# Reordering the maxima products, the query products and VectorE's query work in a fused attention and feed-forward kernel

## The chip, the cores and the metric

The kernel runs on all eight cores of one Trainium2 chip. Every core computes 256 of the 2048 tokens and holds all keys and values; the cores exchange nothing. The metric is the device time of the slowest core, in microseconds, as the median of several runs.

## The reference, cut to what matters

One layer, post-norm, on x of shape (2048, 128):

```
c_q  = x @ W_DQ + b_DQ          c_kv = x @ W_DKV + b_DKV            # 32 wide
q    = [c_q @ W_UQ + b_UQ, c_q @ W_QR + b_QR]    per head 128 + 32, 8 heads
k    = [c_kv @ W_UK + b_UK, x @ W_KR + b_KR]     per head 128 + 32
v    = c_kv @ W_UV + b_UV
attn = softmax(q k^T / sqrt(160));  o = attn @ v;  a = o @ W_O + b_O
x1   = layernorm(x + a)
y    = (silu(x1 @ Wg^T) * (x1 @ Wu^T)) @ Wd^T     # integer weights / 127, hidden 384
out  = layernorm(x1 + y)
```

## The kernel before, in words

The weights that lift the latents to heads are folded into the queries, so the keys of all heads are one tensor of 64 features by 2048 keys. A head's scores are computed transposed (keys on the partitions, 256 tokens along the free axis), in 4 steps of 512 keys; 8 heads make 32 steps, numbered g = 4*hd + s with s from 0 to 3.

Precision is kept by splitting: each score tile is two products, one of the high part of the keys with both parts of the query (`q_hl`, L750), one of the low part of the keys with the high part of the query (`q_hm`, L751). Row 65 of `q_hm` carries each token's shift, the maximum of its scores, so that the exponential cannot overflow. The exact maximum needs the scores once more, token-wise: 8 "maxima products" per head (`piece(n)`, L714, 128 tokens by 512 keys each, in the two halves of `mscore`), which VectorE reduces (`maximum(n)`, L472). A maxima product waits until the product two before it has been reduced. `pieces_at[g]` says which products stand in step g: pairs that run one head ahead, so that the last pair of the next head stands in s = 0. In s = 1 VectorE joins a head's maxima (`head_maxima`, L477), forms the shifts (`shifts`, L484), and SyncE moves them by DMA into `q_hm` (L264), where the scores of the next head wait for them.

The other instructions of a step:

- TensorE: `scores(g + 1)`, eight matmuls into one of two score buffers, which must wait for the exponential of step g - 1; in s = 3 the query product of head hd + 3 (`queries`, L657) into `misc`; in s = 0 the projection of head hd - 2 (`project_context`, L822) and the contraction of head hd - 1 with the values (`contract`, L759 and L766).
- ScalarE: the exponential of the step (L438), after a query product two copies of it (L378, L381), and one copy of a contraction (L418).
- VectorE: besides the maxima, the low part of the query (`queries_lo`, L491, of `misc`), the copy of its high part into `q_hm` (`queries_hi`, L496), the addition of the projected context into the residual (L519).
- GpSimd: two additions per step that fold a step's exponentials for the denominator (L341, L350).

The order is written by hand: each engine has one instruction queue, filled by a loop over the steps. TensorE's projection in s = 0 waits for the low part of head hd + 2 (it overwrites `misc`). In step 4 VectorE adds the output bias into the residual (L573), behind a product that spreads the bias (L690), and the first contraction waits for it.

Of the kernel before, what the change touches and what calls it, by code (L numbers as in the profile page):

```python
# [16 lines left out]
def attention_ffn(nc, x, xT, latw, qw, wqr, vw, ffw, out):  # L17
# [10 lines left out]
    HEADS, R = wqr.shape[1], wqr.shape[2]  # L28
# [36 lines left out]
    PRE = (2, 4, 6, 8)  # L65
    pieces_at = [[n for n in range(HP + sum(counts[:g]), HP + sum(counts[:g + 1])) if n < PIECES] for g in range(NG)]

    Q_EARLY = 3
    PROJECT_STEP, SHIFT_STEP, ROW_STEP, QUERY_STEP = 0, 1, 2, 3

    WFFN_AT, WHI_AT = STEPS + 1, 2 * STEPS + 1

    def queries_in(g):

        hd, s = STEP[g]
        return hd + Q_EARLY if s == QUERY_STEP and hd + Q_EARLY < HEADS else None

    ctx = ExitStack()
    with ctx:
# [386 lines left out]
        def _(dve):  # L466
            def maximum(n):
                hd, k = divmod(n, HP)
                c, t = divmod(k, TT)

                dve.wait_ge(piece_ok, n + 1)
                nc.vector.reduce_max(mx_part[:, hd * TT + t, c:c + 1], bank(4 + n % 2), AX.X).then_inc(piece_max, 1)  # L472
# [14 lines left out]
            def queries_lo(hd):  # L487


                dve.wait_ge(qhh_ok, queries_due(hd))  # L490
                nc.vector.tensor_tensor(q_hl[FEAT:P, head_cols(hd)], query_ps(hd)[FEAT:P, :], q_hh[FEAT:P, head_cols(hd)],  # L491
                                        ALU.subtract).then_inc(qlo_ok, 1)

            def queries_hi(hd):

                nc.vector.tensor_copy(q_hm[0:FEAT, head_cols(hd)], q_hh[0:FEAT, head_cols(hd)]).then_inc(qhm_ok, 1)  # L496
# [60 lines left out]
            for g, (hd, s) in enumerate(STEP):  # L557
                if g == 0:
                    for n in pieces_at[0][:PRE[0]]:
                        maximum(n)  # L560
                    queries_lo(1)
                    for n in pieces_at[0][PRE[0]:PRE[2]]:
                        maximum(n)
                    queries_lo(2)
                if g == 2:

                    dve.wait_ge(bias_ps, 1)
                    nc.vector.tensor_tensor(bias_sb[:, :], bias_out, bo_sb, ALU.add).then_inc(bias_ok, 1)
                if g == STEPS:

                    dve.wait_ge(bias_ps, 2)
                    dve.wait_ge(in_res, 16)
                    nc.vector.tensor_tensor(resid[:, :, :], bias_out.unsqueeze(1).to_broadcast([P, TT, D]), resid[:, :, :],  # L573
                                            ALU.add).then_inc(resid_ok, 1)
                if queries_in(g) is not None:
                    queries_lo(queries_in(g))
                if s == ROW_STEP and hd and hd + Q_EARLY - 1 < HEADS:
                    queries_hi(hd + Q_EARLY - 1)
                pieces = pieces_at[g][PRE[2] if g == 0 else 0:]
                if s == SHIFT_STEP and hd + 1 < HEADS:  # L580

                    later = [n for n in pieces if n >= (hd + 2) * HP]
                    for n in pieces[:len(pieces) - len(later)]:
                        maximum(n)
                    head_maxima(hd + 1)
                    shifts(hd + 1)
                    for n in later:
                        maximum(n)
                else:
                    for n in pieces:  # L590
                        maximum(n)
                if s == PROJECT_STEP and hd > 1:
                    denominators(hd - 2)
                    add_context(hd - 2)
# [44 lines left out]
        def _(pe):  # L639
# [254 lines left out]
                piece(n)  # L894

            for g, (hd, s) in enumerate(STEP):
                first = s == 1
                if queries_in(g) is not None:

                    if hd > 1:  # L900
                        pe.wait_ge(added, (hd - 1) * TT)
                    pe.wait_ge(qlo_ok, hd + Q_EARLY)
                    if hd:
                        pe.wait_ge(qhi_late, hd)

                    pe.wait_ge(parts_in, 4 * 16)
                    queries(queries_in(g))
                if g == 1:

                    pe.wait_ge(wvo_ok, 2)  # L910
                    output_bias()
                if first:
                    for n in pieces_at[g]:
                        piece(n)
                if g and g + 1 < NG:
                    scores(g + 1)
                if g == 3:
                    spread_bias()
                if not first:
                    for n in pieces_at[g][PRE[3] if g == 0 else 0:]:  # L920
                        piece(n)
                if s == PROJECT_STEP and hd > 1:

                    pe.wait_ge(qlo_ok, min(hd + Q_EARLY, HEADS))
                    pe.wait_ge(qhi_late, min(hd, HEADS - Q_EARLY))
                    project_context(hd - 2)
                if s == PROJECT_STEP and hd:
                    if hd == 1:

                        pe.wait_ge(resid_ok, 1)  # L930
                    contract(hd - 1)
# [86 lines left out]
```

## Time and profile before

| | |
|---|---|
| Median of 3 runs | 109.36 us (109.32 to 109.56) |
| The profiled execution's own time | 109.74 us |
| Its span, slowest core | 108.0 us |
| Spans of the eight cores | 106.7 to 108.0 us |
| Granted TensorE clock, slowest core | 0.999 |
| Busy: TensorE matmul | 98.9 us (92%) |
| Busy: GpSimd | 73.2 us (68%) |
| Busy: VectorE | 66.3 us (61%) |
| Busy: ScalarE | 54.7 us (51%) |

Busy time of matmuls counts overlapping instructions and modelled ends, so 92% does not mean that TensorE streams all the time; where it waits has to be read from the gaps in front of its weight loads (engine "PEld" in the rows).

### The profile page before, as it was taken

To read this page: it belongs to the slowest core of one execution; us is meant where nothing else is said; L and a number is where in the kernel's file an instruction comes from. 1 tells how busy PE (TensorE), PEld (TensorE's weight loads), DVE (VectorE), ACT (ScalarE), POOL (GpSimd) and SP (SyncE) were. 2 spreads that over 40 slices of the span, in tenths; PEclk is the share of its full clock that TensorE was granted. 3 is DMA by queue.
4 is the path that set the end of the run, shared out by engine and by line. 5 is a ranking of instruction groups with operands and counts; after the bars stand their busy time and mean duration, and the time that the engine had idled before them with its cause. 6 is when DMAs were issued, how large, how long until landed. Compare 5 with 4: busy or idle time off the path is not lost.

```text
span 108.0 us, 2320 instructions; the slowest of 8 cores (106.7 to 108.0 us)
## 1 busy us (share of the span) xinstructions
PE 98.9 (92%) x867; PEld 70.8 (66%) x867; DVE 66.3 (61%) x157; ACT 54.7 (51%) x81; POOL 73.2 (68%) x86
## 2 busy tenths in 40 slices
PE   6969999999989999999999999999999999997920
PEld 2334536865885787597688669759877869562910
DVE  5201969387779669569957956975882020955551
ACT  3235672762575397267249427715734847911400
POOL 2027359809999969959977996996899899302020
PEclk9999999999999999999999999999999999999999
DMA  2999800010000000000000000000000000000001
GB/s 51 199 268 305 285 15 6 0 31 0 0 6 0 0 0 6 3 1 0 3 7 3 0 0 1 0 6 1 0 0 6 0 0 0 6 0 0 0 3 49
DMA packets 5983, 3.41 MB, mean 32 GB/s; under 512 B 4273, under 2 KB 5011, under 8 KB 5972
## 3 DMA queue, kind: packets, MB, share of 16 engines
q1 hardware_dynamic: 5784, 2.96, 11.6%
q10 hardware_dynamic: 188, 0.30, 0.9%
q8 instruction: 7, 0.11, 0.4%
q14 instruction: 4, 0.03, 0.1%
HBM read 2.88 MB, written 0.13 MB: 28 GB/s over the span
## 4 chain that ended last, share of the span: by engine, by line
PE 70%; DMA 9%; issue 7%; DVE 7%; SPq 1%; POOLq 1%; POOL 1%; DVEq 0%
PE mscore L714 16%; PE ctx_ps L759 14%; PE score L750 13%; PE score L751 13%; DMA xT_sb<-in_xT 5%; DVE mx_part L472 4%; DMA q_hm<-shift 4%; PE score L650 3%; PE misc L822 3%; PE ctx_ps L672 2%; PE misc L657 2%; PE score L664 1%; SPq L264 1%; PE mscore L766 1%; DVE shift L484 1%
## 5 line engine op out<-in xcount | busy, mean ns | idle before, releaser
L472 DVE TENSOR_REDUCE mx_part<-mscore 128x1 f32<-128x512 f32 x64 | 41.2, 686 | 16.0 <-PE mscore L714 15.4
L341 POOL TENSOR_TENSOR p_half<-p_f 128x512 f32<-128x512 f32 x30 | 38.4, 1281 | 5.3 <-ACT p_f L438 5.3
L438 ACT ACTIVATE p_f<-score 128x1024 f32<-128x1024 f32 x32 | 32.2, 1026 | 14.4 <-PE score L751 13.6
L750 PE MATMUL score<-q_hl,k_hi 128*128 128x256 f32 x128 | 32.4, 288 | 0.5 <-DMA q_hm<-shift 0.5
L751 PE MATMUL score<-q_hm,k_lo 65*128 65x256 f32 x128 | 31.8, 284 | 0.0
L750 PEld LDWEIGHTS score<-q_hl,k_hi 128*128 128x128 f32 x128 | 24.4, 191 | 2.5 <-DMA q_hm<-shift 1.0
L714 PE MATMUL mscore<-k_hi,q_hh 128*128 128x512 f32 x64 | 25.0, 440 | 1.0
L751 PEld LDWEIGHTS score<-q_hm,k_lo 65*128 65x128 f32 x128 | 24.4, 191 | 0.6
L350 POOL TENSOR_TENSOR p_fold<-p_half 128x256 f32<-128x256 f32 x30 | 22.3, 743 | 2.4
L759 PE MATMUL ctx_ps<-p_f,vals 128*32 128x256 f32 x256 | 18.9, 382 | 0.0
L714 PEld LDWEIGHTS mscore<-k_hi,q_hh 128*128 128x128 f32 x64 | 11.0, 189 | 9.3 <-issue 8.6
L759 PEld LDWEIGHTS ctx_ps<-p_f,vals 128*32 128x32 f32 x256 | 9.3, 109 | 6.3 <-DVE resid L573 0.2
L766 PE MATMUL ctx_ps<-p_fold,ones 128*32 128x256 f32 x56 | 13.2, 379 | 0.0
L418 ACT COPY ctx_sb<-ctx_ps 128x512 f32<-128x512 f32 x7 | 4.1, 587 | 15.3 <-PE ctx_ps L766 15.3
L360 POOL TENSOR_TENSOR rstd<-veps,mhalf 128x2 f32<-128x2 f32 x2 | 1.4, 700 | 10.8 <-DVE veps L534 10.8
L642 PE MATMUL mscore<-busy_w 128*128 128x512 bf16 x22 | 7.2, 495 | 1.1 <-DVE per_row L542 1.1
L491 DVE TENSOR_TENSOR q_hl<-misc,q_hh 64x256 fp32r<-64x256 f32 x8 | 3.4, 428 | 7.1 <-ACT q_hh L378 6.9
L298 POOL TENSOR_TENSOR k_lo<-k_f,k_hi 64x512 fp32r<-64x512 f32 x4 | 5.0, 1270 | 3.0 <-ACT k_f L373 3.0
L766 PEld LDWEIGHTS ctx_ps<-p_fold,ones 128*32 128x32 f32 x56 | 6.2, 110 | 0.0
L642 PEld LDWEIGHTS mscore<-busy_w 128*128 128x128 bf16 x22 | 2.5, 120 | 4.6 <-issue 2.5
L519 DVE SCALAR_TENSOR_TENSOR resid<-misc,rden,resid 128x128 f32<-128x128 f32 x14 | 4.3, 347 | 1.5 <-PE misc L822 1.3
L650 PE MATMUL score<-xT_sb,latw_sb 128*128 128x512 f32 x8 | 4.4, 631 | 0.0
(108 smaller groups left out, 89.7 us busy)
## 6 DMA issues: line engine op xcount, KB each, us to landing
xT_sb<-in_xT SPq DMA_DIRECT2D x4, 256.0 KB, 6.5
vw_sb<-in_vw SPq DMA_DIRECT2D x1, 708.0 KB, 8.9
wint<-in_ffw SPq DMA_DIRECT2D x1, 576.0 KB, 10.3
qw_sb<-in_qw ACTq DMA_DIRECT2D x1, 264.0 KB, 3.2
q_hm<-shift SPq DMA_DIRECT2D x14, 0.5 KB, 2.0
den<-ctx_sb SPq DMA_DIRECT2D x14, 0.5 KB, 2.0
resid<-in_x SPq DMA_DIRECT2D x1, 128.0 KB, 8.9
out<-resid SPq DMA_DIRECT2D x2, 64.0 KB, 1.6
```

Of the source, the lines that this page charges most:

```text
L298: nc.gpsimd.tensor_tensor(k_lo1[0:FEAT, chunk(c)], k_f[:, chunk(c)], k_hi2[0:FEAT, chunk(c)], ALU.subtract).then_inc(klo_ok, 1)
L341: nc.gpsimd.tensor_tensor(p_half[g % 4][:, :], p_f[g % NP][:, 0:2 * T], p_f[g % NP][:, 2 * T:4 * T], ALU.add).then_inc(half_ok, 1)
L350: nc.gpsimd.tensor_tensor(p_fold[g % NF][:, :], p_half[g % 4][:, 0:T], p_half[g % 4][:, T:2 * T], ALU.add).then_inc(fold_ok, 1)
L438: nc.scalar.activation(p_f[g % NP][:, :], score[g % 2][:, :], ACT.Exp, scale=SCALE).then_inc(pf_ok, 1)
L472: nc.vector.reduce_max(mx_part[:, hd * TT + t, c:c + 1], bank(4 + n % 2), AX.X).then_inc(piece_max, 1)
L642: nc.tensor.matmul(dst, busy_w[:, :], busy_w[:, 0:1].to_broadcast([P, CH]), start=True, stop=True)
L650: nc.tensor.matmul(bank(c), wk_sb, xT_sb[:, chunk(c)], start=True, stop=True).then_inc(k_ps, 1)
L714: nc.tensor.matmul(bank(4 + n % 2), q_hh[:, tile * P:(tile + 1) * P], k_hi2[:, chunk(c)], start=True, stop=True).then_inc(piece_ok, 1)
L750: nc.tensor.matmul(o, k_hi2[:, kt], q_hl[:, head_cols(hd)], start=True, stop=False)
L751: last = nc.tensor.matmul(o, k_lo1[:, kt], q_hm[:, head_cols(hd)], start=False, stop=True)
L759: return nc.tensor.matmul(ctx_ps[q * R:(q + 1) * R, 0:T], vals[:, kt, :], p_f[g % NP][:, a * T:(a + 1) * T], start=(kt < VG - 1 or kt == K ...
L766: return nc.tensor.matmul(sums_ps(STEP[g][0]), ones[:, :], p_fold[g % NF][:, :], start=(s == 0), stop=(s == STEPS - 1), skip_group_check=True)
```

## The change

In TensorE's loop the maxima products of a step now always stand in front of the scores; before, that was so in s = 1 only. The query product moves from s = 3 to s = 2. On VectorE the low part of a query moves from the step of the query product to two steps later, which is s = 0 of the next head, in front of that step's maxima. The copy into `q_hm` moves from s = 2, in front of the maxima, to s = 3, behind them. ScalarE's copies of a query follow the query product to s = 2.

```diff
-    PROJECT_STEP, SHIFT_STEP, ROW_STEP, QUERY_STEP = 0, 1, 2, 3
+    PROJECT_STEP, SHIFT_STEP, ROW_STEP, QUERY_STEP = 0, 1, 3, 2
...
-                if queries_in(g) is not None:
-                    queries_lo(queries_in(g))
-                if s == ROW_STEP and hd and hd + Q_EARLY - 1 < HEADS:
-                    queries_hi(hd + Q_EARLY - 1)
+                if g > 1 and queries_in(g - 2) is not None:
+                    queries_lo(queries_in(g - 2))
                 pieces = pieces_at[g][PRE[2] if g == 0 else 0:]
...
                 else:
                     for n in pieces:
                         maximum(n)
+                if s == ROW_STEP and hd and hd + Q_EARLY - 1 < HEADS:
+                    queries_hi(hd + Q_EARLY - 1)
...
-                first = s == 1
                 if queries_in(g) is not None:
...
-                if first:
-                    for n in pieces_at[g]:
-                        piece(n)
+                for n in pieces_at[g][PRE[3] if g == 0 else 0:]:
+                    piece(n)
                 if g and g + 1 < NG:
                     scores(g + 1)
                 if g == 3:
                     spread_bias()
-                if not first:
-                    for n in pieces_at[g][PRE[3] if g == 0 else 0:]:
-                        piece(n)
```

## Rows read from the trace of the kernel before

**Rows 1.** The page, part 4: shares of the span in the chain that ended last.

```profile
PE 70%; DMA 9%; issue 7%; DVE 7%; SPq 1%; POOLq 1%; POOL 1%; DVEq 0%
```

**Rows 2.** Waits: who waited for whom, us in total, times, longest.

```profile
PEld mscore L714 <- issue: 8.6, 26, 0.5
```

**Rows 3.** Windows: stretch, its length, busy us by engine, granted clock, DMA.

```profile
54.38:63.67 9.29, 9.17 (x89) 7.19 (x85) 7.08 (x16) 5.14 (x7) 7.95 (x9) 1.00 0.03 1
...
72.95:81.90 8.95, 8.93 (x89) 7.00 (x85) 6.55 (x15) 4.62 (x5) 7.61 (x8) 1.00 0.04 2
```

**Rows 4.** Timeline of TensorE's weight loads, steps 13 to 16: start, length, instruction, idle before.

```profile
54.38 0.30 PEld L714 LDWEIGHTS mscore<-k_hi,q_hh 128*128 128x128 f32 x2 [0.41 <-issue]
...
58.72 0.19 PEld L714 LDWEIGHTS mscore<-k_hi,q_hh 128*128 128x128 f32 x1 [0.21 <-issue]
...
59.90 0.19 PEld L714 LDWEIGHTS mscore<-k_hi,q_hh 128*128 128x128 f32 x1
```

**Rows 5.** Timeline of VectorE, the same steps.

```profile
54.92 1.29 DVE L472 TENSOR_REDUCE mx_part<-mscore 128x1 f32<-128x512 f32 x2 [1.07 <-PE mscore L714]
56.13 0.28 DVE L496 CAST q_hm<-q_hh 64x256 fp32r<-64x256 f32 x1
57.32 1.29 DVE L472 TENSOR_REDUCE mx_part<-mscore 128x1 f32<-128x512 f32 x2 [0.91 <-PE mscore L714]
58.64 0.43 DVE L491 TENSOR_TENSOR q_hl<-misc,q_hh 64x256 fp32r<-64x256 f32 x1
59.10 2.64 DVE L472 TENSOR_REDUCE mx_part<-mscore 128x1 f32<-128x512 f32 x4
```

**Rows 6.** Timeline of TensorE: projections (J) of three heads, one with its weight load.

```profile
60.84 0.60 PE L822 MATMUL misc<-wvo,ctx_sb 128*128 128x128 f32 x4
...
79.07 0.61 PE L822 MATMUL misc<-wvo,ctx_sb 128*128 128x128 f32 x4
...
86.21 0.53 PEld L822 LDWEIGHTS misc<-wvo,ctx_sb 128*128 128x128 f32 x4
...
86.33 0.61 PE L822 MATMUL misc<-wvo,ctx_sb 128*128 128x128 f32 x4
```

**Rows 7.** Timelines of VectorE and TensorE and the chain, steps 1 to 4.

```profile
27.18 1.28 DVE L472 TENSOR_REDUCE mx_part<-mscore 128x1 f32<-128x512 f32 x2
28.37 0.28 DVE L568 TENSOR_TENSOR bias_sb<-ctx_ps,vw_sb 128x128 f32<-128x128 f32 x1
...
29.96 0.39 PE L750 MATMUL score<-q_hl,k_hi 128*128 128x256 f32 x1 [0.27 <-DMA q_hm<-shift]
...
31.19 0.22 PE ctx_ps L690 x2
...
33.00 0.42 DVE L573 TENSOR_TENSOR resid<-ctx_ps,resid 128x256 f32<-128x256 f32 x1
...
33.52 0.85 PE L759 MATMUL ctx_ps<-p_f,vals 128*32 128x256 f32 x11
```

**Rows 8.** Timelines of ScalarE and TensorE in front of step 28's scores.

```profile
83.16 1.98 ACT L438 ACTIVATE p_f<-score 128x1024 f32<-128x1024 f32 x2 [0.51 <-PE score L751]
...
84.33 0.36 PE L750 MATMUL score<-q_hl,k_hi 128*128 128x256 f32 x1 [0.25 <-DMA q_hm<-shift]
```

**Rows 9.** Timeline of GpSimd, step 15's addition.

```profile
59.29 1.28 POOL L341 TENSOR_TENSOR p_half<-p_f 128x512 f32<-128x512 f32 x1
```

**Rows 10.** Timelines of GpSimd and VectorE at the end; two lines' durations, min/median/max.

```profile
91.78 1.06 POOL L350 TENSOR_TENSOR p_fold<-p_half 128x256 f32<-128x256 f32 x1
...
92.29 0.84 DVE L607 TENSOR_TENSOR p_fold<-p_half 128x256 f32<-128x256 f32 x1
...
L607 DVE TENSOR_TENSOR p_fold<-p_half x2: 425/630/836, 92.3 to 93.8; 128x256 f32<-128x256 f32 x2
...
L496 DVE CAST q_hm<-q_hh x5: 275/275/277, 37.6 to 74.7; 64x256 fp32r<-64x256 f32 x5
```

**Rows 11.** The page, part 2: GB/s moved in 40 slices of 2.7 us.

```profile
GB/s 51 199 268 305 285 15 6 0 31 0 0 6 0 0 0 6 3 1 0 3 7 3 0 0 1 0 6 1 0 0 6 0 0 0 6 0 0 0 3 49
```

## The prediction

> **What bounds the kernel now.** I read the page's chain of waits first: the matrix products alone are 70% of it, spread over the maxima products (L714), the two score products (L750, L751) and the context products (L759) [rows 1]. So TensorE's one queue in program order is the kernel, and what counts is where it stands still. The table of waits puts the largest stop in front of the weight loads of the maxima products, 8.6 us in 26 times, with no releaser named [rows 2]. The windows then give the price of one head: 9.29 us with a query product in it, 8.95 us in the last head that still has maxima products, all at full granted clock [rows 3].
>
> The timelines explain the stop. P(g) is the pair of maxima products of step g, S(g) its eight score matmuls as issued for the step named, Q the query product, J and C the projection and the contraction of an older head. A maxima product may load only when VectorE has reduced the product two before it, so the second of each pair waits for the second maximum of the pair before. Times from the load of P(13), 54.38 [rows 4]: its first maximum starts 0.54 later and the pair of maxima takes 1.29, so it ends at +1.83 [rows 5]. The pair of P(14) starts at 57.32 and ends at 58.61; the load that waits for it is at 58.72 [rows 4, 5]. A hand-over from VectorE to TensorE thus costs 0.11. From that load over the eight score matmuls to the next pair's load is 1.18 (58.72 to 59.90) [rows 4]. The order of a head before is P(13) S(14) S(15) P(14) Q S(16) P(15) S(17) P(16) J C: two handovers come so close behind each other that TensorE stops, at P(15) and P(16), and the second is made worse by the low part of the query (L491, 0.43 us), for which VectorE is not done when the first product of P(15) is there: that pair starts at 59.10 only [rows 5].
>
> **The change, part by part.** Nothing is added or removed: the same 64 maxima products, 128+128 score matmuls, 5 late queries, 8 low parts. All that changes is order. The new order of a head is P(13) S(14) Q P(14) S(15) P(15) S(16) P(16) S(17) J C.
>
> *A head with a query (four: steps 5 to 8, 9 to 12, 13 to 16, 17 to 20).* Loads counted from P(13)'s. P(14)'s second product waits for +1.83, so it loads at +1.94. P(15) loads 1.18 later, +3.12. Its maxima start 0.54 after the load, as P(13)'s did: +3.66, end +4.95. P(16)'s second product loads at +5.06, S(17) lies behind it, and the next load, J's, comes at +6.24. J's first matmul follows its load by 0.12 when score matmuls stand in front of it (86.21 to 86.33), so +6.36 [rows 6]. Before, J's first matmul is at 60.84, +6.46 [rows 6]. From J to the next P nothing changes (60.84 to 63.67, 2.83 us) [rows 3, 6]. Gain 0.10; the same sum by the matmuls' own starts gives 0.06 to 0.08, so I take 0.08, four times: 0.32. It is small because there are now three hand-overs with one score block each between them, where before there were two; what is won is the low part's delay.
>
> *The last head with maxima (steps 21 to 24).* It has no query and no low part, so before had little to lose: its first load at 72.95 [rows 3], J's matmul at 79.07 [rows 6], +6.12. The new order is bound by the same hand-overs, +6.36 or, with the rounding just taken off, +6.38. Loss 0.26.
>
> *The start (steps 1 to 4).* Products P(1) and S(2) stay. Their maxima run 27.18 to 28.46 [rows 7]. New: Q, then P(2), whose second product loads at 28.46 + 0.11 = 28.57; S(3); P(3) loads at 28.57 + 1.18 = 29.75. VectorE has the bias addition first (28.37 to 28.65 [rows 7]), so P(2)'s maxima end 1.29 behind 28.67, at 29.96, and P(3)'s second loads at 30.07, then S(4). Before, S(4) could not start until 29.96, when the row of shifts had come by DMA [rows 7]; that wait is now covered by P(3). S(4)'s last matmul is at 30.07 + 1.18 = 31.25; 0.12 later the bias product takes 0.22 [rows 7], P(4)'s pair follows at 31.59, where P(3)'s maxima (29.75 + 0.54 + 1.29 = 31.58) are just ready, and S(5) at 32.05 takes a further 0.96 (1.18 less the second maxima product's 0.22). The contraction C(0) can begin at about 33.05. Before it began at 33.52, behind a residual addition that VectorE did at 33.00 [rows 7]; in the new order that addition goes ahead of the maxima, at about 31.9 to 32.3, and no longer gates. Gain 0.47.
>
> *The moved vector work.* The low part now runs two steps later, behind a copy (L496, 0.28 [rows 5]) at +4.87 to +5.15 and thus, with its own 0.43, until +5.6. J waits for it and loads at +6.24: cover 0.5; without cover it would cost what sticks out. The maxima of P(16) come after it, end near +6.9, and are needed by P(17) at +9.2: hidden behind J and C. ScalarE's two query copies move one step ahead with Q, between the exponentials of steps 14 and 15. It is busy 5.14 of 9.29 us, 0.5 more than in the head without a query (4.62) [rows 3], and S(15) is done only at about +3.4, so those 0.5 are hidden; uncovered they would delay one exponential by as much. No DMA is added; rows of shifts are issued as early as before or earlier.
>
> *The end.* With the last maxima 0.4 us earlier relative to J, the last row of shifts goes out earlier too. It gives nothing: S(28) starts at 84.33 with the row named as releaser, yet the exponential of step 26, whose score buffer it takes, is the first of two that take 1.98 from 83.16, so it ends near 84.18, and a hand-over behind that is the same load time [rows 8]. The stall on the DMA goes and the exponential is late next.
>
> Sum: 0.47 + 0.32 - 0.26 = 0.53 us off. The profiled execution takes 109.74 with a span of 108.0; it becomes 109.21. It stands 0.38 above the median 109.36, so the median becomes 108.83, which I round to 108.85. The bounds of the terms: head 0 to 0.12 each, last head -0.30 to -0.15, start 0.2 (only the DMA wait covered) to 0.55. Together a gain of 0.88 at most and a loss of 0.1 at most, 108.5 to 109.45.
>
> **A port that two engines share.** In the last steps a fold of VectorE (L607) starts at 92.29 while GpSimd's fold runs until 92.84 (91.78 + 1.06), and takes 0.84 instead of 0.425 [rows 10]: it stood still until 0.13 before GpSimd ended, and ran whole after that. The copy L496 moves behind P(15)'s maxima. The five copies are all at 275 to 277 ns [rows 10], but each starts when GpSimd is about to fall idle. In the new order the copy starts at 3.66 + 1.21 = +4.87 (1.21 as 54.92 to 56.13 [rows 5]), and GpSimd starts its 1.28 us addition of step 15 at 59.29, +4.91 [rows 9]. This is a tie within 0.04 us. If VectorE is first, GpSimd waits about 0.1 us, in front of about 1 us of idle: nothing. If GpSimd is first, the copy stands until 0.13 before +6.19, ends at +6.34, the low part ends at +6.79, and J loads at +6.90 instead of +6.24: I take 0.65 us each head. The copy's 256 elements in 276 ns, against 425 for the fold's 256, say that it reads two at a time and so can meet this block at all.
>
> The Trainium skill ("SBUF — State Buffer", Who interferes with whom) says that fp32 copies within SBUF take the port pair shared with GpSimd exclusively, that whoever issues first has it for the whole instruction and the other fully blocks. By that rule the price above is all or nothing, 108.85 or 111.5. The fold's row agrees with the rule.
>
> **The rivals.** (1) GpSimd wins the tie. For it: the lead of VectorE is smaller than the rounding of my sum. Against it: the sum has VectorE first, and if GpSimd does not slow while both want the port (a fair share in place of a block), 1.28 us would cost the copy at most its own 0.28. Price: four times 0.65, and an estimated 0.1 in the last head, where P(24)'s maxima and with them the last row of shifts come some 1.2 us later and take the place of the exponential in front of S(28): -0.53 + 2.60 + 0.1 = +2.17, 111.5. It becomes slower than before from the first lost tie of the four (+0.12), clearly from the second (+0.77, 110.1). (2) The hand-overs cost more than the head's rows show, so the four heads gain nothing and the last loses 0.3, against 0.2 to 0.47 from the start: 109.2 to 109.45, no change. For it: three waits in place of two. Against: every piece of the new chain stands in a row. (3) Q in step 2 waits for its weights' DMA, issued near 21 us. In the traffic row the ninth slice (21.6 to 24.3) carries 31 GB/s, those behind it none [rows 11], so the transfer is over by 24.3 and Q wants it at 27.9. Were it not, up to 1.4 us would be lost, +0.9, 110.2. (4) The change gives more: C(0) and the heads at the upper bounds, 108.5.
>
> **How the numbers follow.** A measurement of this kernel can tell about 0.2% from no change, 0.22 us. Forecast (VectorE first, sum as above, 108.5 to 109.14, (4) included): 0.60. (2), 109.14 to 109.58: 0.13. (1): 0.22, of which all ties lost 0.14 and one to three lost 0.08. (3) and other unnamed effects: 0.05. Faster 0.61 (0.01 from unnamed gains), same 0.13, slower 0.26. The likeliest case alone has 108.5 to 109.1. For 8 in 10 the range must go into rival (1), to two lost ties: 108.5 to 110.2, leaving out the lost-all case and a little on either side.
>
> **What would show it.** After: the copy L496 at 276 ns in all five places, or at 1.4 us (rival 1); J's first matmul 6.36 to 6.38 after P's first load in every head with maxima; the context products' first row near 33.05 with no wait on the residual; no DMA wait before S(4) and S(28), but one of about the same size on the exponential of step 26; the wait of L714's loads spread over three places a head. The forecast is wrong if L491's end comes later than +6.1, or if the period of a head is over 9.29.

## The result and the profile after

The kernel after takes 109.08 us in the median (20 runs) against 109.53 of the kernel before in the same rounds. The ratio is 0.9957 with an interval of 0.9940 to 0.9973, so 0.47 us less (0.30 to 0.66). Executions in which cores of one die ran at a lower granted clock are left out of all ratios and means. The forecast was 0.53 less; its median of 108.85 stood on a median before of 109.36, measured ahead of these rounds. The profiled execution took 109.46 us with a span of 107.7; its slowest core is core 5, that of the rows of before is core 7, and in before core 5's span was 107.7 too. Spans of single cores differ by up to 2 us inside one execution, mostly through the loads at the start, and are too coarse for half a microsecond.

So besides the times I use a distance inside one core: from the first joining of maxima on VectorE (L477) to the last denominators (the reciprocal out of `score` near 95.8 us, L503), cut at the first maxima of P(1), P(5), P(9), P(13), P(17) and P(21). In the kernels of before and after the eight cores agree on it to 0.07 us. Each column is the length of one stretch, in us; the fourth to the eighth are the four heads with a query in them and the last stretch.

```
kernel                 to P(1)  start  5>9   9>13  13>17  17>21  21>end   total
before                 10.02    9.17   9.28  9.28  9.29   9.28   22.58    78.91
after                  10.03    8.75   9.20  9.20  9.20   9.20   22.86    78.44
difference             +0.01   -0.42  -0.08 -0.08 -0.09  -0.08   +0.28    -0.47
forecast                       -0.47  -0.08 -0.08 -0.08  -0.08   +0.26    -0.53
```

("start" is P(1) to P(5). The column "to P(1)" hardly differs from kernel to kernel and is left out from here on.)

The profile of after answers the groups of before one by one. First the shares by engine of the page's chain of waits, which answer [rows 1]:

```profile
PE 78%; issue 7%; DMA 6%; DVE 4%; ACT 1%; POOLq 1%; POOL 1%; SPq 0%; DVEq 0%
```

And the line of the waits that answers [rows 2] (us in total, times, longest):

```profile
PEld mscore L714 <- issue: 8.9, 31, 0.5
```

The share of the matrix products in the chain rose from 70% to 78% and VectorE's and the DMAs' fell from 7 and 9% to 4 and 6%, yet the stops in front of the maxima products did not shrink: 8.9 us in 31 times. The gain is in their sizes and places. The windows, from P(13)'s load to P(17)'s and from P(21)'s to the next head's S(25), the columns as in [rows 3]:

```profile
53.98:63.18 9.20, 9.20 (x89) 7.15 (x85) 7.07 (x16) 5.21 (x7) 8.08 (x9) 1.00 0.04 3
72.38:81.61 9.23, 9.12 (x89) 7.06 (x85) 6.49 (x15) 4.69 (x5) 8.11 (x9) 1.00 0.04 2
```

A head with a query went from 9.29 to 9.20, the last from 8.95 to 9.23. The order now costs the same with and without a query. The timeline of the weight loads of one such head:

```profile
53.98 0.30 PEld L714 LDWEIGHTS mscore<-k_hi,q_hh 128*128 128x128 f32 x2 [0.41 <-issue]
...
55.39 0.19 PEld L657 LDWEIGHTS misc<-cq_parts,wq_parts 98*128 98x128 f32 x1
55.51 0.19 PEld L714 LDWEIGHTS mscore<-k_hi,q_hh 128*128 128x128 f32 x1
55.92 0.19 PEld L714 LDWEIGHTS mscore<-k_hi,q_hh 128*128 128x128 f32 x1 [0.22 <-issue]
...
57.10 0.19 PEld L714 LDWEIGHTS mscore<-k_hi,q_hh 128*128 128x128 f32 x1
57.47 0.19 PEld L714 LDWEIGHTS mscore<-k_hi,q_hh 128*128 128x128 f32 x1 [0.18 <-issue]
...
58.65 0.19 PEld L714 LDWEIGHTS mscore<-k_hi,q_hh 128*128 128x128 f32 x1
59.05 0.19 PEld L714 LDWEIGHTS mscore<-k_hi,q_hh 128*128 128x128 f32 x1 [0.21 <-issue]
```

TensorE's matmuls there, the first of the projection:

```profile
60.35 0.61 PE L822 MATMUL misc<-wvo,ctx_sb 128*128 128x128 f32 x4
```

The three hand-overs of the forecast are the three stops of about 0.2 us in front of the second products: +1.94, +3.49 and +5.07 from the first load, where the forecast has +1.94 and +5.06 for the two that it names. The projection's first matmul is at +6.37. The middle one, where the second product of P(15) waits for the maxima of P(14), is not in the sum, and costs nothing more, as the maxima of P(15) begin behind it as the sum has them. VectorE at the same place:

```profile
54.52 1.29 DVE L472 TENSOR_REDUCE mx_part<-mscore 128x1 f32<-128x512 f32 x2 [1.42 <-PE mscore L714]
56.06 1.29 DVE L472 TENSOR_REDUCE mx_part<-mscore 128x1 f32<-128x512 f32 x2 [0.25 <-PE mscore L714]
57.65 1.29 DVE L472 TENSOR_REDUCE mx_part<-mscore 128x1 f32<-128x512 f32 x2 [0.29 <-PE mscore L714]
58.85 0.27 DVE L496 CAST q_hm<-q_hh 64x256 fp32r<-64x256 f32 x1
59.16 0.43 DVE L491 TENSOR_TENSOR q_hl<-misc,q_hh 64x256 fp32r<-64x256 f32 x1
```

GpSimd at the same place, and then the durations of line L496 (ns, min/median/max):

```profile
58.87 1.42 POOL L341 TENSOR_TENSOR p_half<-p_f 128x512 f32<-128x512 f32 x1
```

```profile
L496 DVE CAST q_hm<-q_hh x5: 274/274/278, 40.4 to 77.3; 64x256 fp32r<-64x256 f32 x5
```

The copy L496 starts at +4.87, to the hundredth where the forecast put it, and GpSimd's addition 0.02 behind it. VectorE won the tie: the copy takes its whole 0.27, GpSimd's addition 1.42 in place of the 1.28 of [rows 9], and nobody waits for that. All five copies of this core went so. On one other core the fifth copy, the one behind P(23) in the last head, was lost. VectorE on core 2, then GpSimd:

```profile
75.80 1.44 DVE L496 CAST q_hm<-q_hh 64x256 fp32r<-64x256 f32 x1
```

```profile
75.80 1.29 POOL L341 TENSOR_TENSOR p_half<-p_f 128x512 f32<-128x512 f32 x1
```

No low part stands behind that copy, and the core's total is that of the others. On core 5 the low part L491 ends at +5.61 with the projection's load at +6.25.

At the start, VectorE's maxima (it had 27.18 for the first pair in [rows 7], here 27.36, both cores' clocks counted from their own start):

```profile
28.55 0.28 DVE L568 TENSOR_TENSOR bias_sb<-ctx_ps,vw_sb 128x128 f32<-128x128 f32 x1
28.75 1.28 DVE L472 TENSOR_REDUCE mx_part<-mscore 128x1 f32<-128x512 f32 x2
30.48 1.29 DVE L472 TENSOR_REDUCE mx_part<-mscore 128x1 f32<-128x512 f32 x2 [0.45 <-PE mscore L714]
31.89 0.42 DVE L573 TENSOR_TENSOR resid<-ctx_ps,resid 128x256 f32<-128x256 f32 x1
```

On TensorE the first contraction begins right behind S(5), with no wait on the residual:

```profile
33.07 0.28 PE L751 MATMUL score<-q_hm,k_lo 65*128 65x256 f32 x1
33.28 0.64 PE L759 MATMUL ctx_ps<-p_f,vals 128*32 128x256 f32 x8
```

Taking off the 0.18 between the cores, C(0) is at 33.10 against 33.52 before and the forecast's 33.05. The end, where [rows 8] had the DMA as releaser in front of S(28), in the chain of waits:

```profile
82.87 1.04 ACT p_f L438
83.91 0.14 issue
84.04 0.36 PE score L750
```

Now the exponential of step 26 releases it, after a stop of 0.43 in front of its weight load, as predicted.

### The profile page after: what moved, and what is told of

It reads as the page before. It is cut to its first block, busy times and chain, and to the rows that moved or that the text cites. A ratio compares the mean times of both kernels' runs of the same rounds, so it can differ in the third digit from the quotient of the medians.

```text
span 107.7 us, 2320 instructions; the slowest of 8 cores (106.1 to 107.7 us)
## 1 busy us (share of the span) xinstructions
PE 99.1 (92%) x867; PEld 70.8 (66%) x867; DVE 66.2 (62%) x157; ACT 55.2 (51%) x81; POOL 73.9 (69%) x86
## 4 chain that ended last, share of the span: by engine, by line
PE 78%; issue 7%; DMA 6%; DVE 4%; ACT 1%; POOLq 1%; POOL 1%; SPq 0%; DVEq 0%
PE mscore L714 18%; PE ctx_ps L759 17%; PE score L750 14%; PE score L751 14%; DMA xT_sb<-in_xT 6%; PE score L650 3%; PE misc L822 3%; DVE mx_part L472 2%; PE ctx_ps L672 2%; PE misc L657 2%; PE score L664 1%; ACT p_f L438 1%; PE mscore L766 1%; POOLq L79 1%; POOL rstd L360 1%
## 5 line engine op out<-in xcount | busy, mean ns | idle before, releaser
L341 POOL TENSOR_TENSOR p_half<-p_f 128x512 f32<-128x512 f32 x30 | 39.1, 1304 | 4.1 <-ACT p_f L438 4.1
L438 ACT ACTIVATE p_f<-score 128x1024 f32<-128x1024 f32 x32 | 32.7, 1027 | 18.0 <-PE score L751 17.6
L714 PE MATMUL mscore<-k_hi,q_hh 128*128 128x512 f32 x64 | 25.5, 447 | 0.6
L491 DVE TENSOR_TENSOR q_hl<-misc,q_hh 64x256 fp32r<-64x256 f32 x8 | 3.4, 427 | 7.3 <-ACT q_hh L378 7.1
L314 POOL COPY wq<-wqr_sb 33x256 f32<-33x256 f32 x2 | 0.7, 391 | 5.5 <-DMA wqr_sb<-in_wqr 5.5
```

Of the source, the lines that this page charges most:

```text
L341: nc.gpsimd.tensor_tensor(p_half[g % 4][:, :], p_f[g % NP][:, 0:2 * T], p_f[g % NP][:, 2 * T:4 * T], ALU.add).then_inc(half_ok, 1)
L438: nc.scalar.activation(p_f[g % NP][:, :], score[g % 2][:, :], ACT.Exp, scale=SCALE).then_inc(pf_ok, 1)
L714: nc.tensor.matmul(bank(4 + n % 2), q_hh[:, tile * P:(tile + 1) * P], k_hi2[:, chunk(c)], start=True, stop=True).then_inc(piece_ok, 1)
```

## The experiments

All are timed beside the kernel before on the same chip (109.67 to 109.77). "Total" and the stretches are those of the table above.

**1. The start alone.** The kernel before, with the new order in steps 2 to 4 only and the first query product in step 2:

```diff
-        return hd + Q_EARLY if s == QUERY_STEP and hd + Q_EARLY < HEADS else None
+        return hd + Q_EARLY if s == (QUERY_STEP if hd else 2) and hd + Q_EARLY < HEADS else None
...
-                if queries_in(g) is not None:
+                if g == STEPS:
+                    queries_lo(Q_EARLY)
+                if hd and queries_in(g) is not None:
                     queries_lo(queries_in(g))
...
-                first = s == 1
+                first = s == 1 or 1 < g < 5
```

> Only the start is changed (steps 1 to 4: maxima products first, query product in step 2, its low part in step 4); from step 5 on the order is the one before. Theory (the sum of the trace: start 0.42, heads 4 x 0.08, last head -0.28): 0.42 us faster than before, the next pair's load after the first contraction 0.42 earlier and nothing after that. Rival (the gain is the low part's delay that goes in every head): at most 0.1 faster.

Measured: ratio 0.998 (0.9956 to 1.0004). Start 8.76, all else as before, total 78.48, 0.43 less. By the traces the start's whole gain is its own and does not depend on the heads; the timed ratio alone, 0.22 us less with an interval that takes in zero, would not show it.

**2. The heads alone.** The kernel after, with the old order in steps 2 to 4:

```diff
-        return hd + Q_EARLY if s == QUERY_STEP and hd + Q_EARLY < HEADS else None
+        return hd + Q_EARLY if s == (QUERY_STEP if hd else 3) and hd + Q_EARLY < HEADS else None
...
-                if g > 1 and queries_in(g - 2) is not None:
+                if g == 3:
+                    queries_lo(Q_EARLY)
+                elif g > 5 and queries_in(g - 2) is not None:
                     queries_lo(queries_in(g - 2))
...
-                for n in pieces_at[g][PRE[3] if g == 0 else 0:]:
-                    piece(n)
+                first = g > 4 or g < 2
+                if first:
+                    for n in pieces_at[g][PRE[3] if g == 0 else 0:]:
+                        piece(n)
...
+                if not first:
+                    for n in pieces_at[g]:
+                        piece(n)
```

> The start (steps 2 to 4) has the order before, everything from step 5 on the new one. Theory: four heads give 0.33 and the last takes 0.28, so 0.05 faster, that is the same. Rival (the heads make the gain): 0.3 to 0.5 faster.

Measured: ratio 0.9999 (0.9985 to 1.0013). Start 9.16, heads 9.20, end 22.85, total 78.86, 0.05 less. The new order of the heads, which is most of the diff, brings nothing by itself: four times 0.08 is paid back in the last head. By the traces experiments 1 and 2 add up to after's 0.47 (0.43 + 0.05).

**3. The old order in the last head.** The kernel after, with the maxima products behind the scores in steps 22 to 24:

```diff
-                for n in pieces_at[g][PRE[3] if g == 0 else 0:]:
-                    piece(n)
+                first = not 21 < g < 25
+                if first:
+                    for n in pieces_at[g][PRE[3] if g == 0 else 0:]:
+                        piece(n)
...
+                if not first:
+                    for n in pieces_at[g]:
+                        piece(n)
```

> The changed kernel, with the scores in front of the maxima products again in steps 22 to 24 alone. Its last head then costs 6.12 instead of 6.38 from the first load to the projection. But the copy into q_hm, behind the maxima of step 23, would start at about +5.6, in the middle of GpSimd's addition (+4.9 to +6.2). If a copy is blocked until GpSimd's instruction ends (block): the copy takes about 0.74 us in place of 0.28, the maxima of step 24 and the last row of shifts come 0.3 later, the DMA is last in front of step 28's scores again and takes 0.27 back: the time of the changed kernel. If the two only share (no block): 0.28 faster than the changed kernel, 0.75 faster than before.

Measured: ratio 0.9944 (0.9924 to 0.9965). The end takes 22.62 to 22.69, total 78.25: 0.19 less than after: neither the 0.28 of a port that is shared nor the nothing that I had put on the block. The block itself is there. VectorE on core 3:

```profile
77.56 0.75 DVE L496 CAST q_hm<-q_hh 64x256 fp32r<-64x256 f32 x1
78.24 1.27 DVE L472 TENSOR_REDUCE mx_part<-mscore 128x1 f32<-128x512 f32 x2
```

GpSimd on the same core:

```profile
76.89 1.28 POOL L341 TENSOR_TENSOR p_half<-p_f 128x512 f32<-128x512 f32 x1
```

The copy falls into the middle of GpSimd's addition and ends 0.14 behind its end (78.31 against 78.17), so it ran whole from 0.14 before that end. What the block then costs is less than I had it: the maxima of P(24) follow 0.47 late, and S(28) waits for the row of shifts again (see below), but that leaves only 0.04 to 0.11 of loss against before's end of 22.58. As a timed ratio, experiment 3 isn't told apart from after (0.9957). The first matmul of S(28) on core 3:

```profile
83.49 0.39 PE L750 MATMUL score<-q_hl,k_hi 128*128 128x256 f32 x1 [0.36 <-DMA q_hm<-shift]
```

**4. The same with the copy in a gap.** Experiment 3, and the copy of `q_hm` moved back to s = 2 in front of the maxima, where GpSimd was expected idle:

```diff
-    PROJECT_STEP, SHIFT_STEP, ROW_STEP, QUERY_STEP = 0, 1, 3, 2
+    PROJECT_STEP, SHIFT_STEP, ROW_STEP, QUERY_STEP = 0, 1, 2, 2
...
                     queries_lo(queries_in(g - 2))
+                if s == ROW_STEP and hd and hd + Q_EARLY - 1 < HEADS:
+                    queries_hi(hd + Q_EARLY - 1)
...
-                if s == ROW_STEP and hd and hd + Q_EARLY - 1 < HEADS:
-                    queries_hi(hd + Q_EARLY - 1)
```

> As the one before it, and the copy moved to step 2 of each head in front of the maxima, where GpSimd is idle. Both theories: the copy at 0.28 us everywhere, GpSimd's addition of the fourth step at 1.28 instead of 1.41, and 0.28 us faster than the changed kernel, 0.75 faster than before. If it is no faster than the changed kernel, the loss of the last head is not the three hand-overs.

Measured: ratio 0.9944 (0.9924 to 0.9965). The end is 22.58, before's own figure: the last 0.28 is got back whole. But the first head takes 9.33 (9.33 to 9.43 over the cores), 0.13 more, total 78.31 (up to 78.40). On core 3 the first copy has found GpSimd's fold, which runs from 37.31 to 38.05. VectorE, then GpSimd:

```profile
37.48 0.71 DVE L496 CAST q_hm<-q_hh 64x256 fp32r<-64x256 f32 x1
```

```profile
37.31 0.74 POOL L350 TENSOR_TENSOR p_fold<-p_half 128x256 f32<-128x256 f32 x1
```

The other four copies take 0.27 to 0.30. In experiment 1, which has its copy in the same place, the first one takes 0.69 to 0.73 as well, without a cost. The gap that the kernel before had there closes in the first head once the start is 0.4 us shorter. That the blocked copy is what costs the 0.13 here is argued: the maxima of P(6) come behind it, and on core 3 the second product of P(7) stands for 0.41 where after has 0.18 in the same place of a head.

**5. The copy later by one short instruction.** The kernel after with a reduction of 0.15 us, whose result nobody reads, in front of the copy:

```diff
+                    nc.vector.reduce_max(idle[:, :], mx_part[:, head_tiles(0), :], AX.X)
                     queries_hi(hd + Q_EARLY - 1)
```

> The changed kernel with one small reduction (about 0.16 us, result unused) in front of the copy on VectorE in each head, so that the copy starts about 0.15 us behind the start of GpSimd's addition instead of 0.02 in front of it. Block: the copy takes 1.2 to 1.4 us in all five heads, the low part and the projection that waits for it come 0.65 late in four of them, 2.6 to 2.8 us slower than the changed kernel, about 111.7. Sharing: the copy takes 0.3 to 0.55, and the time is that of the changed kernel, since the projection has 0.5 us of cover.

Measured: 111.60 us, ratio 1.0169 (1.0123 to 1.0215). On core 1 VectorE, GpSimd, the projection's weight load, and the durations of the five copies (ns):

```profile
50.08 0.15 DVE L592 TENSOR_REDUCE idle<-mx_part 128x2 f32<-128x8 f32 x1
50.15 1.39 DVE L497 CAST q_hm<-q_hh 64x256 fp32r<-64x256 f32 x1
51.57 0.43 DVE L492 TENSOR_TENSOR q_hl<-misc,q_hh 64x256 fp32r<-64x256 f32 x1
```

```profile
50.10 1.28 POOL L342 TENSOR_TENSOR p_half<-p_f 128x512 f32<-128x512 f32 x1
51.46 0.72 POOL L351 TENSOR_TENSOR p_fold<-p_half 128x256 f32<-128x256 f32 x1
```

```profile
52.05 0.41 PEld L824 LDWEIGHTS misc<-wvo,ctx_sb 128*128 128x128 f32 x3 [0.52 <-DVE q_hl L492]
```

```profile
L497 DVE CAST q_hm<-q_hh x5: 1380/1386/1403, 40.4 to 79.5; 64x256 fp32r<-64x256 f32 x5
```

The copy starts 0.05 behind GpSimd and is lost: 1.39 us, all five times. The projection, whose load the forecast's rival put at +6.90 when the tie is lost, comes at +6.85 (52.05 less 45.20, the load of P(9)) and names the low part as its releaser. Each of the four heads takes 9.79, 0.59 more than after; the total is 80.77, 2.33 more, less than the 2.6 to 2.8 expected. Each head costs 0.59 in place of 0.65, and the lost copy of the last head costs nothing (the end takes 22.86, as in after). This is the case of rival 1 of the forecast. The Trainium skill ("SBUF — State Buffer", Who interferes with whom) has it that a copy in VectorE's two-port mode and GpSimd lock each other out for the whole instruction and that the order of issue decides. The rows above and those of after agree, but for the last 0.13 us: the copy ends 0.16 behind GpSimd's end (51.54 against 51.38), where a whole one takes 0.28. A swing of 0.07 us in the order (from 0.02 ahead to 0.05 behind) made 2.3 us of time. The same section says that a VectorE instruction with at most one input in SBUF, outside the two-port modes, does not contend with GpSimd; the low part L492 (one input in PSUM) ran in 0.43 beside GpSimd's fold at 51.46, as it does alone.

**6. The low part at once.** The kernel after with the low part in the step of its query product, in front of the step's maxima:

```diff
-                if g > 1 and queries_in(g - 2) is not None:
-                    queries_lo(queries_in(g - 2))
+                if queries_in(g) is not None:
+                    queries_lo(queries_in(g))
```

> The changed kernel with the low part of the query in the query product's own step, in front of its maxima, as the kernel before had it. VectorE then waits for ScalarE, whose copy ends at about +3.0, before it can reduce the pair of that step: the maxima start at +3.5 in place of +2.1. Theory: 1.2 us more in each of four heads and about 1.3 in the start, 5 to 6.5 us slower than the changed kernel, 114 to 115.5. Rival (the place of the low part does not matter, the order on TensorE does): within 0.3 us of the changed kernel.

Measured: 115.84 us, ratio 1.0551 (1.0509 to 1.0592). Heads 10.49, start about 10.05, total about 84.9: 1.29 per head, 6.5 in all, at the upper edge of what was expected. VectorE on core 7:

```profile
50.39 0.43 DVE L491 TENSOR_TENSOR q_hl<-misc,q_hh 64x256 fp32r<-64x256 f32 x1 [1.22 <-ACT q_hh L378]
50.85 2.63 DVE L472 TENSOR_REDUCE mx_part<-mscore 128x1 f32<-128x512 f32 x4
```

The low part stands for 1.22 us for ScalarE's copy of the query, with the step's maxima queued behind it. A delay of the low part is thus a condition of the new order: query product early, low part late. Whether one step would do in this order was not tried.

**7. The query product one step earlier still, in the order of before.** The kernel before with the query product in s = 1 and the low part one step behind it:

```diff
-    PROJECT_STEP, SHIFT_STEP, ROW_STEP, QUERY_STEP = 0, 1, 2, 3
+    PROJECT_STEP, SHIFT_STEP, ROW_STEP, QUERY_STEP = 0, 1, 2, 1
...
-                if queries_in(g) is not None:
-                    queries_lo(queries_in(g))
+                if g and queries_in(g - 1) is not None:
+                    queries_lo(queries_in(g - 1))
```

> The kernel before with its order of products and scores, but the query product at the head of step 1 and its low part in front of the maxima of step 2, where VectorE is idle for 1.1 us. Theory: with the low part out of the way of two close hand-overs every head costs what the last one costs, 6.12, and 0.12 for the query product, instead of 6.46: 4 x 0.22 = 0.88 us faster than before, about 108.65. Rival (only the order of products and scores matters): same as before.

Measured on the stretches: start 9.29, heads 9.07, 9.07, 9.07 and 8.95, end 22.59, total 78.06 (within 0.03 on all eight cores), 0.85 less than before, as expected. The stretches have to be read with care: the query product now stands in front of a head's maxima products, so its 0.12 falls into the stretch before. That makes the start 0.12 longer and P(17) to P(21) shorter by as much again; per head with a query the gain is 0.21, where after's is 0.08, and the last head loses nothing. VectorE on core 0, where P(13)'s first load is at 52.92:

```profile
54.79 0.43 DVE L491 TENSOR_TENSOR q_hl<-misc,q_hh 64x256 fp32r<-64x256 f32 x1
...
57.30 1.29 DVE L472 TENSOR_REDUCE mx_part<-mscore 128x1 f32<-128x512 f32 x2 [0.15 <-PE mscore L714]
```

The low part stands behind P(13)'s maxima, those of P(15) start at +4.38 in place of +4.72 in [rows 5], and the projection's first matmul is at +6.12, the figure of the last head before, in place of +6.46.

The copies take 0.29, but for the last of the five, which on all eight cores meets GpSimd's fold and takes about 0.56, at no cost. So the low part in front of P(15)'s maxima is what cost the kernel before its time, as far as this run can say: it moves the query product with the low part, and no run moves the low part alone. After takes the low part from there too, but gets less than half of the gain. The comparison with the last head (experiment 4) suggests that the changed order of maxima and scores on TensorE takes the rest; no run has that order and the query in s = 1. The timed ratio, though, is 0.9959 (0.9938 to 0.998), 0.45 us (0.22 to 0.68), half of what the traces of all its cores have. The spans of single cores in the timed executions say where the other half may be: in the mean the shortest core of an execution is 0.75 us shorter than in the kernel before (105.98 against 106.73), the longest only 0.43 (107.43 against 107.87). For after, in experiment 11, they are 0.47 and 0.49.

**8. The same with the new start.** Experiment 7 with `first = s == 1 or 1 < g < 5` and the first late low part in step 4, both as in experiment 1.

> As the one before it, with the changed kernel's order in the start (maxima products first in steps 1 to 4, low part of the fourth head in step 4). Theory: the two gains add up, 0.42 + 0.88 = 1.3 us faster than before, about 108.2, 0.8 faster than the changed kernel. If they don't add, something behind the heads (GpSimd's chain or a row of shifts) has become the bound.

Measured: 109.08 us, ratio 0.9932 (0.9901 to 0.9963), 0.75 less where 1.3 was expected. The total is 77.62 to 77.68 (1.29 less at best) on four cores. On the other four one stretch, P(13) to P(17), takes 9.15, 9.44, 10.04 and 10.07 in place of 9.07. On one of them, core 5, TensorE's weight load for S(16):

```profile
56.88 0.19 PEld L752 LDWEIGHTS score<-q_hl,k_hi 128*128 128x128 f32 x1 [1.15 <-DMA q_hm<-shift]
```

The line of L264, the DMAs of the rows of shifts, ends so:

```profile
DMA to landing us min/median/max: 1.9/2.0/3.7
```

And the DMA view from 52.3 to 57 us (queue: packets, MB, share of 16 engines; then issues, KB each, median us to landing):

```profile
q14 instruction: 1, 0.01, 2.5%
...
q_hm<-shift SPq DMA_DIRECT2D x2, 0.5 KB, 2.8
```

And the same view of core 7, which had no delay:

```profile
q14 instruction: 1, 0.01, 0.6%
...
q_hm<-shift SPq DMA_DIRECT2D x2, 0.5 KB, 2.2
```

A row of shifts, 0.5 KB, landed 3.7 us after its issue where the median is 2.0, and S(16) waited. The profile lists transfers of a kind that it calls "instruction", on queues q8 and q14. One of them, on q14, begins 1.2 to 1.5 us after that row's issue on every core, and all eight cores side by side, in us, show how the two go together:

```
core                                     4     2     7     6     1     0     3     5
the q14 transfer takes                0.39  0.45  0.48  0.58  0.86  0.97  1.81  1.85
the row of shifts lands after         2.36  2.35  2.48  2.60  2.75  3.05  3.70  3.66
P(13) to P(17)                        9.07  9.07  9.07  9.07  9.15  9.44 10.07 10.04
```

The longer the one, the later the other, and from a landing of about 2.7 us on the stretch grows by what the row is later. Which of the two delays the other, or whether something else delays both, is not shown; no run took the instruction transfers away.

**9 and 10. The shifts earlier.** If S(16) waits for the row of shifts, the row should go out earlier. In experiment 8 (9) and in experiment 7 (10) VectorE joins the maxima and forms the shifts in s = 0, right behind the last maxima:

```diff
-                if s == SHIFT_STEP and hd + 1 < HEADS:
-                    later = [n for n in pieces if n >= (hd + 2) * HP]
...
+                for n in pieces:
+                    maximum(n)
+                if s == PROJECT_STEP and hd + 1 < HEADS:
                     head_maxima(hd + 1)
                     shifts(hd + 1)
...
                     pe.wait_ge(qhi_late, min(hd, HEADS - Q_EARLY))
+                    if hd > 2:
+                        pe.wait_ge(added, (hd - 2) * TT)
```

> The kernel of e8 with the joined maxima and the shifts of the next head formed in step 0, right behind the last maxima and in front of the denominators and the addition of the context, so that their DMA goes out about 0.65 us earlier. In e8 the row of shifts is due 0.5 us after its usual landing, and on cores where one DMA took up to 3.7 us a head took 9.4 to 10.1 instead of 9.07. Theory (late DMAs on some core take back what the order gains): the steps themselves are no shorter, 9.07 a head and 77.6 to 77.7 us from the first joined maxima to the last denominators, but fewer cores are late: 108.2 to 108.5, a ratio of 0.988 to 0.991 against 0.993. Rival (the rest was chance of few runs): the same ratio as e8.

> The kernel of e7 with the same earlier shifts. In e7 the marked stretch is 0.83 us shorter than before on all eight cores of the profiled execution, but the timed ratio gives 0.45. Theory (late rows of shifts): 0.75 to 0.85 us faster than before, ratio 0.9925. Rival: again about 0.996.

Measured: ratios 0.9968 (0.9947 to 0.999) and 0.9965 (0.9945 to 0.9983). The transfer is issued about 0.65 us earlier, and still six cores of experiment 9 take 9.37 to 9.66 in the same stretch, with landing times of up to 3.5 to 3.8 us; in experiment 10 the worst is 9.63 on one core. Both expectations missed. More slack in front of this transfer did not remove the late ones in these traces, so that the margin alone was too small falls as the whole cause. What changed is the neighbour. The row is now out of the way of the q14 transfer, which begins 1.8 us or more after its issue, but on some cores it meets one on q8. The DMA view of experiment 9's core 5 from 52 to 55 us has it:

```profile
q8 instruction: 1, 0.02, 3.0%
...
q_hm<-shift SPq DMA_DIRECT2D x2, 0.5 KB, 2.8
```

In the sixteen core traces of the two experiments the seven cores whose row lands late, after 3.5 to 3.8 us, are just those on which the q8 transfer begins 1.2 to 1.7 us after the row's issue; on the nine others it begins 2.6 us or more after, and the row lands after 2.0 to 2.1 us. That is a coincidence without an exception in 24 traces with those of experiment 8, and still no run in which the transfers were moved by themselves.

**11. After once more.** The kernel after, unchanged, beside 9 and 10.

> The changed kernel itself beside the two above. Its row of shifts has more room than the kernel before had (about 1.9 against 0.9 us), so its timed ratio should agree with the 0.47 us of its trace: 0.9957, and it should be slower than e9 by 0.7 to 0.8 us.

Measured: ratio 0.9964 (0.9945 to 0.9983), start 8.75, heads 9.20, end 22.86, total 78.43 to 78.53. The expected distance of 0.7 to 0.8 us to experiment 9 is not there (0.9968 against 0.9964). In the sixteen core traces of after and this one, three of the eighty copies lost their tie (1.44 us instead of 0.27), none with a cost above 0.06 us on the totals. All three are the fifth copy, in the last head, whose start lies from 0.02 us ahead of GpSimd's to level with it. The sixty-four copies in heads with a query, the only ones whose loss has a price, were all won, by 0.01 to 0.04 us.

The stretches of 1 to 8 and 11 (of 8, those of an undelayed core):

```
kernel                     start   5>9   9>13  13>17  17>21  21>end  total
before                     9.17    9.28  9.28  9.29   9.28   22.58   78.91
after (and 11)             8.75    9.20  9.20  9.20   9.20   22.86   78.44
1 start alone              8.76    9.28  9.28  9.28   9.28   22.58   78.48
2 heads alone              9.16    9.20  9.20  9.20   9.20   22.85   78.86
3 last head in old order   8.76    9.21  9.21  9.21   9.21   22.65   78.25
4 same, copy in s = 2      8.76    9.33  9.21  9.21   9.21   22.58   78.31
5 copy 0.07 later          8.75    9.79  9.79  9.79   9.79   22.86   80.77
7 query in s = 1           9.29    9.07  9.07  9.07   8.95   22.59   78.06
8 same, new start          8.88    9.07  9.07  9.07   8.95   22.59   77.62
```

## Why the prediction came out, point by point

*The heads* (forecast 0.08 each): 0.08, with the working confirmed in its parts, up to the projection's first matmul at +6.37. Experiment 2 has them apart from the start.

*The last head* (forecast 0.26 lost): 0.28, and experiment 4 got it back by the old order there. One detail was wrong: the stops were to be "spread over three places a head". With a query there are three of about 0.2; without one, in the last head, there are two of 0.34, in front of the second products of P(22) and P(24), and P(23)'s two loads stand together:

```profile
74.32 0.19 PEld L714 LDWEIGHTS mscore<-k_hi,q_hh 128*128 128x128 f32 x1 [0.34 <-issue]
...
75.51 0.42 PEld L714 LDWEIGHTS mscore<-k_hi,q_hh 128*128 128x128 f32 x2
...
77.47 0.19 PEld L714 LDWEIGHTS mscore<-k_hi,q_hh 128*128 128x128 f32 x1 [0.34 <-issue]
```

*The start* (forecast 0.47 gained): 0.42. The step was right, C(0) with no wait on the residual, the DMA wait covered; the term was 0.05 too large. The excess sits in front of C(0): less the 0.18 between the cores, S(5)'s last matmul starts at 32.89, ahead of the sum's 33.01, and C(0) follows 0.21 behind it, where the sum has 0.04. What it waits for there is not shown.

*The port.* The tie went as the sum had it, by 0.02 us instead of the forecast's 0.04. The rival's price was sized at 0.65 a head and measured 0.59 (experiment 5); its total, 2.17 us above before, came out at 1.93 (111.60 against 109.67), and that 111.60 is so near the 111.5 of the forecast is chance, as before itself stood 0.31 higher. The 0.1 that it had for the last head measured nothing. Here the forecast was lucky as much as right: the sum cannot resolve 0.02 us. On the chip the four ties that matter were no coin, sixty-four of sixty-four were won. The three lost copies are all in the last head and say nothing on the price of one lost tie among the four; that was measured only with all of them lost. The sum's reason why the copy can meet the block, its double rate, is not shown either: the fold in [rows 10], at 425 ns for the same 256 elements, met it too.

*The end.* DMA stall gone, exponential late next: as forecast. Only experiment 3 brought the DMA back (0.36 us), and its cost was smaller than I put it there.

*Rivals 2 to 4.* Hand-overs no dearer than in the rows of before, so rival 2 fell; no wait on the query's weights in step 2 (its load, at 28.05, stands 0.12 behind the last one of S(2), the usual distance); nothing beyond the sum.

What the forecast missed lies outside its steps: its own observation, that the low part delays P(15)'s maxima [rows 5], pointed to experiment 7, which changes two small things and gets 0.85 on the traces against after's 0.47. In the times the two are not told apart (0.9959 and 0.9957), and that difference between traces and times stays open. Late rows of shifts on some cores of some executions would explain it, and the spans fit (shortest core 0.75 less, longest 0.43); that is argued from experiments 8 to 10, and no trace of 7 has such a core. By the times the best medians are experiment 8 (0.9932) and experiments 3 and 4 (0.9944), with intervals that overlap after's.

## What to carry to other kernels

When the order of two engines' work is bound by hand-overs, write the chain of one period from single rows (load, start, duration, hand-over); here it gave a period to 0.01 us and showed which stage gains and which one pays. Where a moved instruction needs a port that another engine uses, put its start beside the other's start in the same sum, and treat a lead below the sum's rounding as undecided, with the whole block as its price, 2.3 us here; the traces then tell how firm it is. And when one instruction stands in the way (a low part between two pairs of maxima), try moving little more than that one first: the larger reordering around it gained hardly more than half as much in the traces (0.47 against 0.85), and in the times, where late transfers come in, no less.

## What the runs showed of the hardware

The block on the shared port is decided by hundredths: the copy that starts 0.02 us ahead of GpSimd's addition takes 0.27, and 0.05 behind it 1.39. Between the two, with reported starts level to 0.00 us, three copies of after and experiment 11 were lost. In three cases (experiments 3, 4 and 5) the blocked copy ended 0.14 to 0.16 us after GpSimd's instruction, as if it had run whole from 0.12 to 0.14 before that instruction's end, the same 0.13 as the fold in [rows 10]; and the side that loses by a little, GpSimd in after, pays 0.14. A 0.5 KB transfer of SyncE that lands in 2.0 us in the median took up to 3.8 on single cores, and in 24 core traces it did so only where a transfer of the kind "instruction" began 1.2 to 1.7 us after its issue. In experiment 8 that stopped TensorE for 1.15 us on one core; landings of up to 2.6 us cost nothing there, and one of 2.75 cost 0.08, so the slack behind the usual 2.0 is an estimated 0.65 us. Because the time is that of the slowest core, what one such core loses is lost to the whole: core 3 of experiment 8 keeps 0.25 us of the 1.29.
